# Two of eight blocks of a shared expert computed after the routed tiles, with one register per work item

**Profiler page.** The page is one execution under the profiler, slowest core; times in us unless marked ns, Lnnn a source line. Parts: engine busy times, 40 slices in busy tenths (PEclk is TensorE's granted clock), DMA queues, the critical chain, the costliest instruction groups (busy, mean ns, idle before and its releaser), DMA issues.

```text
span 393.7 us, 7219 instructions
## 1 busy us (share of the span) xinstructions
PE 295.4 (75%) x2620; PEld 184.1 (47%) x2620; DVE 274.0 (70%) x708; ACT 172.8 (44%) x288; POOL 100.3 (25%) x200
## 2 busy tenths in 40 slices
PE   4256888888777678899996989315588884969877
PEld 3113444444434333786676868203354552543535
DVE  6967889989988865488805643135488887687881
ACT  1103367476575565255335676002477665430101
POOL 1135246346342220205731111174300100000000
PEclk9855899999999986689998999855599999888997
DMA  7593456857853022001243666783637655100001
GB/s 246 153 268 100 135 157 217 275 134 228 263 142 109 21 77 97 2 0 53 95 136 118 229 227 215 235 232 93 179 112 208 171 167 163 40 1 0 28 27 53
DMA packets 70306, 53.20 MB, mean 135 GB/s; under 512 B 4864, under 2 KB 67072, under 8 KB 70272
## 3 DMA queue, kind: packets, MB, share of 16 engines
q1 hardware_dynamic: 64640, 41.76, 35.4%
q10 hardware_dynamic: 4096, 6.79, 5.4%
q0 software_dynamic: 1536, 4.20, 3.3%
HBM read 30.90 MB, written 21.63 MB: 133 GB/s over the span
## 4 chain that ended last, share of the span: by engine, by line
PE 43%; DVE 33%; issue 7%; DMA 6%; ACT 5%; POOL 4%; SPq 2%; DVEq 0%; POOLq 0%; ACTq 0%
DVE mx L1571 9%; PE psum L715 4%; PE psum L818 4%; PE psum L832 4%; PE psum L1020 3%; PE psum L664 3%; PE psum L1032 3%; DVE pvT L1920 2%; PE psum L877 2%; DVE rope_ab L1560 2%; PE psum L1122 2%; PE psum L996 2%; PE psum L679 2%; PE psum L805 2%; PE psum L700 2%
## 5 line engine op out<-in xcount | busy, mean ns | idle before, releaser
L1571 DVE TENSOR_REDUCE mx<-psum 128x2 f32<-128x512 f32 x128 | 81.0, 683 | 14.5 <-PE psum L679 13.5
L1163 ACT ACTIVATE prob<-psum 128x1024 f32<-128x1024 f32 x64 | 64.0, 1022 | 43.1 <-PE psum L700 43.1
L679 PE MATMUL psum<-kstk,qstk 64*128 64x256 bf16 x256 | 27.1, 293 | 21.8 <-DVE mx L1571 12.1
L715 PE MATMUL psum<-prob,vt 128*32 128x256 f32 x512 | 37.0, 402 | 4.8 <-ACT prob L1163 3.7
L1343 ACT ACTIVATE prob<-psum 128x1024 f32<-128x1024 f32 x32 | 31.9, 1019 | 13.0 <-PE psum L980 13.0
L475 POOL TENSOR_TENSOR parts<-qk_rest,parts 128x256 bf16<-128x256 f32 (+1 forms) x15 | 13.5, 900 | 55.7 <-ACT parts L1317 52.2
L700 PE MATMUL psum<-qstk,kstk 64*128 64x256 bf16 x256 | 26.2, 292 | 0.8 <-DMA qstk<-mT 0.8
L679 PEld LDWEIGHTS psum<-kstk,qstk 64*128 64x128 bf16 x256 | 9.8, 97 | 35.0 <-DVE mx L1571 23.8
L996 PE MATMUL psum<-prob,vt 128*32 128x128 f32 x512 | 21.7, 292 | 4.5 <-ACT prob L1343 4.5
L805 PE MATMUL psum<-eye,xn 128*128 128x128 f32 x32 | 7.7, 329 | 22.3 <-DVE xn L1855 14.9
L715 PEld LDWEIGHTS psum<-prob,vt 128*32 128x32 f32 x512 | 16.5, 113 | 14.0 <-ACT prob L1163 5.4
(11 more groups left out here) (252 smaller groups left out, 621.8 us busy)
## 6 DMA issues: line engine op xcount, KB each, us to landing
qstk<-stack_scratch SPq DMA_DIRECT2D x32, 256.0 KB, 3.5
stack_scratch<-parts SPq DMA_DIRECT2D x23, 192.0 KB, 2.1
kstk<-key_scratch SPq DMA_DIRECT2D x16, 256.0 KB, 4.3
kstk<-stack_scratch SPq DMA_DIRECT2D x14, 256.0 KB, 6.0
stack_scratch<-parts SPq DMA_DIRECT2D x25, 128.0 KB, 2.1
wup<-in_wup ACTq DMA_DIRECT2D x4, 640.0 KB, 4.6
wdn<-in_wdn ACTq DMA_DIRECT2D x4, 640.0 KB, 6.0
prob<-sorted_x SPq DMA_DIRECT2D x8, 256.0 KB, 4.1
```

The costliest lines, as they stand in the source:

```text
L679: last = nc.tensor.matmul(banks[s][:, nb * D:(nb + 1) * D], qstk[par][rows, pair, nb * P:(nb + 1) * P], kstk[par][rows, pair, :], start=Tr ...
L715: last = nc.tensor.matmul(pv_bank(1)[32 * j:32 * j + 32, g * D:(g + 1) * D], vt[b % 2][:, mb, 4 * t + j, 8:40] if low else vt[b % 2][:, mb ...
L1163: nc.scalar.activation(prob[(b * PAIRS + k) % 3][:], exp_buf(k).rearrange("p a n -> p (a n)"), ACT.Exp, scale=SCALE).then_inc(exp_done, 1)
L1571: nc.vector.tensor_reduce(mx[:, half, :, 4 * s + p4:4 * s + p4 + 1], bank.rearrange("n (b m) -> n b m", b=2), AX_X, ALU.max).then_inc(misc ...
```

**Starting point.**

| | before |
|---|---|
| time, median of 3 runs | 391.71 us (391.51 to 392.6) |
| profiled execution, its own time | 395.81 us |
| span of the profiled execution | 393.7 us |
| TensorE matmul / VectorE / ScalarE / GpSimd busy | 75% / 70% / 44% / 25% |
| matmuls of shared `up` (L818) x32 | 15.0 us busy |
| matmuls of shared `down` (L832) x64 | 15.0 us busy |
| matmuls of `tile_up` (L1020) x124 | 18.0 us busy |
| matmuls of `tile_down` (L1032) x62 | 16.4 us busy |
| transfer `sorted_x` to a tile pair, 256 KB | 4.1 us to landing (median) |
| gather from `sorted_y`, one of 16 | 3.2 us to landing (median) |

**Computes.**

```python
x = x + xattn0(layernorm(x), ctx)                  # A: 16 heads of 8
x = x + ffn0(layernorm(x))                         # B
x = x + xattn1(layernorm(x), ctx)                  # C: 32 heads of 8
x = x + ffn1(layernorm(x))                         # D

def ffn0(h):                                       # h: 1024 tokens x 256
    scores = sigmoid(h @ router.T)                 # 16 experts, two chosen per token
    top2, weights = choose(scores + bias), normalised(scores)
    routed = sum over the two of weight * (relu(h @ w_up[e])**2 @ w_down[e])   # 256 -> 128 -> 256
    shared = relu(h @ shared_up)**2 @ shared_down                              # 256 -> 512 -> 256
    return routed + shared
```

**Patch.**

- The shared expert is computed for blocks 0 to 3, then 4 and 5, and blocks 6 and 7 only after the last tile pair; `add_shared(2)` follows `center(1, 1)`.
- The transposed tile rows are stored backwards, and the address of an item's rows is its number plus its expert, so TensorE reads one register per item, all before the tiles. Buffers share memory anew (`low`), and `gather_buf` leaves out the shared weights.
- `rank()` goes ahead of the last key projection, `expert_weights()` behind the tiles, the first `rest_keys` behind the first tiles, and the last keys are stored one pair earlier.
- The key loads of C for blocks 0 and 1 wait until that block's gathers have landed; block 2's come with its queries.
- In A, the transposes of the row maxima come one spot later (behind `pv`), and VectorE adds the output after the maxima of spot 10. In C, `qT` of block 0 is taken before the norm of block 2.

```diff
+        SHARED_OF = ((0, 4), (4, 2), (6, 2))
...
-        MAXT = {0: {2: (0, 1), 8: (1, 0), 14: (1, 1)}, 7: {}}
-        MAXT.update({b: {6: (b + 1, 0), 14: (b + 1, 1)} for b in range(1, 7)})
+        MAXT = {0: {2: (0, 1), 8: (1, 0), 15: (1, 1)}, 7: {}}
+        MAXT.update({b: {7: (b + 1, 0), 15: (b + 1, 1)} for b in range(1, 7)})
...
-                if n in (2, 6, 10, 13):
+                if n in (2, 6, 10, 12):
...
-            for b in range(SETS):
+            for b in range(2):
+                sp.wait_ge(gathered[b], 32)
                 keys_c_from_dram(b)
             for b in range(NB):
-                if b >= SETS:
+                if b >= 2:
                     keys_c_from_dram(b)
...
             project_keys(2)
+            rank()
             project_keys(3)
-            rank()
...
-                if n in (2, 3, 4):
+                if n in (3, 4):
                     pe.wait_ge(owner_ready, 1)
-                    load_counted(8 * (n - 2), 8 * (n - 1))
+                    experts.extend(counted(mybir.EngineType.PE, 16 * (n - 3), min(16 * (n - 2), TILES)))
...
-                                                xt_all[:, bass.ds(rows[tile], 1), f, :].rearrange("p o n -> p (o n)"),
+                                                low[:, TILES - 1 - tile:TILES - 1 - tile + NE, f * P:(f + 1) * P][:, bass.ds(experts[tile], 1), :
+                                                                                            ].rearrange("p o n -> p (o n)"),
...
-            pe.wait_ge(y_free, 2)
             for n in range(-2, TILE_PAIRS):
+                if n == -1:
+                    pe.wait_ge(y_free, 2)
...
-                if 6 <= n < 10:
-                    load_counted(2 * n + 12, min(2 * n + 14, TILES))
                 if n in (4, 7):
                     turn_keys(2 + n // 7)
+            for n in range(2 * N_SHARED - 2, 3 * N_SHARED):
+                if n >= 2 * N_SHARED:
+                    down(2, n - 2 * N_SHARED)
+                if n + 2 < 3 * N_SHARED:
+                    up(2, n + 2 - 2 * N_SHARED)
...
                     for use in a_uses(b, spot):
+                        if use[0] != "v+wm" or b == NB - 1:
+                            a_use(use, misc(A_AT[use]), A_AT[use])
+                    if spot == 10 and b + 1 < NB:
+                        use = ("v+wm", b)
                         a_use(use, misc(A_AT[use]), A_AT[use])
...
-            expert_weights()
-            rest_keys(0)
             for n in range(TILE_PAIRS + 2):
                 if n < ROW_PAIRS:
                     take_turned(n)
                 if n >= 2:
                     take_tile_y(n - 2)
-                if n in (4, 8, 11):
-                    rest_keys(n // 4 + n // 11)
+                if n in (1, 4, 8, 11):
+                    rest_keys((1, 4, 8, 11).index(n))
+            expert_weights()
             attend_norm(0, 1)
             center(0, 0)
...
             center(1, 1)
+            add_shared(2)
             c_pro(("q", 0))
             c_pro(("xT", 1))
+            c_pro(("qT", 0))
             attend_norm(2, 1)
             center(2, 0)
-            c_pro(("qT", 0))
```

More of the change, by code:

```diff
@@ L119, in build @@
         cb = sb("cb", [P, 1])
-        wup = sb("wup", [P, 2, NCH, INTER])
         wdn = sb("wdn", [P, NCH, D])
@@ L124, in build @@
         rows = sb("rows", [P, 4 * NE + D])
-        xt_all = sb("xt_all", [P, SORTED, 2, P])
-        xnT = xt_all[:, 0:NB].rearrange("p t f n -> p (t f n)").rearrange("p (f n) -> p f n", f=2)
+        low = sb("low", [P, SORTED - 1 + SORTED + NCH, 2 * P])
+        wup = low[:, SORTED - 1 + SORTED:].rearrange("p s n -> p (s n)").rearrange("p (f e i) -> p f e i", f=2, e=NCH)
+        low_flat = low[:, 0:SORTED - 1].rearrange("p s n -> p (s n)")
+        xnT = low_flat[:, 0:2 * TOK].rearrange("p (f n) -> p f n", f=2)
         lgT = sb("lgT", [NE, TOK])
@@ L148, in build @@
         weight = sb("weight", [P, 2, NB])
-        owner = sb("owner", [1, 2, TILES])
+        owner = sb("owner", [1, TILES])
         inv_var = sb("inv_var", [P, NB])
-        owner_i = sb("owner_i", [1, 2, TILES], I32)
+        owner_i = sb("owner_i", [1, TILES], I32)
         hot_t = sb("hot_t", [P, NB, NE])
@@ L155, in build @@
         comb = sb("comb", [P, NB, NE])
-        rel = [sb(f"rel{i}", [P, HALF]) for i in range(2)]
-        act2 = [sb(f"act2{i}", [P, HALF]) for i in range(2)]
+        rel = [low_flat[:, 2 * TOK + i * HALF:2 * TOK + (i + 1) * HALF] for i in range(2)]
+        act2 = [low_flat[:, 2 * TOK + 2 * HALF:2 * TOK + 3 * HALF], sb("act21", [P, HALF])]
         wc = sb("wc", [P, 2, 3 * D])
@@ L305, in tile_xT @@
         def tile_xT(n):
-            return xt_all[:, 2 * n:2 * n + 2].rearrange("p t f n -> p (t f n)")
+            return low[:, 2 * (SORTED - 1) - 2 * n - 1:2 * (SORTED - 1) - 2 * n + 1].rearrange("p t n -> p (t n)")
         def tile_y(n):
@@ L329, in gather_buf @@
         def gather_buf(b, k):
-            return wup[:].rearrange("p f e i -> p (f e i)")[:, (2 * b + k) * D:(2 * b + k + 1) * D]
+            at = (2 * b + k) * D + (2 * b + k >= NB) * (NCH - NE) * INTER
+            return wup.rearrange("p f e i -> p (f e i)")[:, at:at + D]
         def tiles_of(n):
@@ L343, in times_of, with counted @@
             return len([m for m in range(n) if m % depth == r])
-        def counted(which, engine, first, last):
+        def counted(engine, first, last):
             return nc.values_load_multi_w_load_instructions(
-                owner_i[0:1, which, first:last], engines=[engine], min_val=0, max_val=(NE, SORTED)[which] - 1,
+                owner_i[0:1, first:last], engines=[engine], min_val=0, max_val=NE - 1,
                 bass_reorder=False,
@@ L450, in build, with y_banks, shared_rows, shared_width @@
         wm_bank, lg_bank, rank_bank = psum[:, 6, 0:D], psum[:, 7, 0:NB * NE], psum[:, 6, 0:P + NE]
-        def y_banks(y):
-            return psum[:, 2:4, :] if y % 2 == 0 else psum[:, 6:8, :]
+        def y_banks(c):
+            return psum[:, 2:4, :] if c == 0 else psum[:, 7:8, :]
+        def shared_rows(c):
+            first, n = SHARED_OF[c]
+            return slice(first * P, (first + n) * P)
+        def shared_width(c):
+            return SHARED_OF[c][1] * P
         def stack_rows(par, ten, half):
@@ L635, in _ @@
                 store_pair(n)
-                if n in (2, 6, 10, 13):
-                    p = (2, 6, 10, 13).index(n)
+                if n in (2, 6, 10, 12):
+                    p = (2, 6, 10, 12).index(n)
                     sp.wait_ge(k_lo, p + 1)
@@ L763, in a_use @@
                 kind, b = use[0:2]
-                pe.wait_ge(misc_free, u - 3 + banks_of(use))
+                late = any(u == A_AT["v+wm", x] + 3 for x in range(NB - 1))
+                pe.wait_ge(misc_free, u - 3 + banks_of(use) + late)
                 if kind == "max":
@@ L815, in up @@
                     pe.wait_ge(k_raw, n + 1)
-                pe.wait_ge(xt_free, 4 * c + 4)
+                if c == 2:
+                    pe.wait_ge(r_done, TILE_PAIRS - 1 + n % 2)
+                pe.wait_ge(xt_free, sum(SHARED_OF[c]))
                 for f in range(2):
-                    last = nc.tensor.matmul(psum[:, n % 2, :], wup[:, f, NE + g, :],
-                                            xnT[:, f, c * HALF:(c + 1) * HALF], start=(f == 0), stop=(f == 1))
+                    last = nc.tensor.matmul(psum[:, n % 2, 0:shared_width(c)], wup[:, f, NE + g, :],
+                                            xnT[:, f, shared_rows(c)], start=(f == 0), stop=(f == 1))
                 last.then_inc(h_full, 1)
@@ L828, in down @@
                     pe.wait_ge(lg_taken, 1)
-                    pe.wait_ge(slots_ready, 1)
-                for j in range(4):
+                for j in range(SHARED_OF[c][1]):
                     last = nc.tensor.matmul(y_banks(c)[:, j // 2, (j % 2) * D:(j % 2 + 1) * D],
@@ L910, in _ @@
             project_keys(2)
+            rank()
             project_keys(3)
-            rank()
             up(0, 0)
             up(0, 1)
[L915 to L919, removed]
+            experts = []
             for n in range(2 * N_SHARED):
@@ L1007, in turn, with tile_up @@
                     for f in range(2):
-                        last = nc.tensor.transpose(psum[:, 6 + n % 2, (2 * t_ + f) * P:(2 * t_ + f + 1) * P],
+                        last = nc.tensor.transpose(psum[:, 6 + n % 2, (2 - 2 * t_ + f) * P:(3 - 2 * t_ + f) * P],
                                                    tile_x(n)[:, (2 * t_ + f) * P:(2 * t_ + f + 1) * P], eye[:])
                 last.then_inc(t_full, 1)
-            def tile_up(n, rows):
+            def tile_up(n, experts):
                 pe.wait_ge(t_done, min(n + 1, ROW_PAIRS))
@@ L1042, in _ @@
                 if 0 <= n + 1 < TILE_PAIRS:
-                    tile_up(n + 1, rows)
+                    tile_up(n + 1, experts)
                 if n >= 0:
                     tile_down(n, experts)
```

(25 more changed lines are left out.)

**Effect.** Run time went down by 3.3%.

| | before | after |
|---|---|---|
| time, median of 4 runs | 392.15 us (391.51 to 392.67) | 379.89 us (377.18 to 383.48) |
| ratio | | 0.9665, 95% interval 0.9591 to 0.9739 |
| profiled execution: its own time, span | 395.81 us, 393.7 us | 378.31 us, 376.2 us |

The kernel is faster by 12.3 us by the medians. The ratio leaves out one slow run of the kernel after (383.48 us), which its median still counts; by the ratio the gain is 0.0335 x 392.15 = 13.1 us. The two profiled executions lie further apart, by 17.5 us: from the first scores of C to the last addition, where the diff changes little, before took 109.1 us and after 106.4, while six other traces of this study took 108.0 to 110.1. So the difference of the two traces is read only up to C's first scores.

The account below looks back on a forecast made before the run. It took TensorE's shared expert to bound the start of the tiles, with the scatters ahead of the tile loads as next bound. Gains of 5 + 1 + 1 + 3 + 1 + 1 = 12 us, less 1, gave 381 us, between 376.5 and 387.

Parts of the forecast that it names:

- The tiles start 5 us sooner: Between router and first tile: without a shared-expert quarter and two VectorE jobs, the first tile product comes near 206, 5 us sooner.
- the scatters are the next bound: Ahead of the tiles: loads wait for the scatters at 202.98; the earlier rank moves them up by about 1.5 us.
- its slower case: Gap before the tiles: TensorE falls to its lower clock, tiles and moved products take longer, near 394 us; slower: chance 0.04.
- 1 us for contention: Whole kernel: 1 us taken off the summed gain of 12 us.
- One register per item gives 1 us: Among the tiles: fewer register loads may save 1 us.
- the earlier key stores 1 us: Before the first gathers: storing the last keys one pair earlier frees the last result stores by about 1 us.
- The moved quarter of the shared expert fits behind the tiles: While VectorE and TensorE wait 12.9 us for the first gathers: about 7 us of products plus activation latency fit.
- The gathers land 3 us sooner: First block's second gather, beside six key loads: should land in about its median 3.2 us, some 3 us sooner.
- Earlier transposed queries give 1 us: Before the second attention: taking the transposed queries earlier is worth 1 us.
- The first attention gains 1 us: First attention: VectorE waits 9.7 us for TensorE's maxima; the new order removes only part, perhaps 1 us.

**Why the prediction was right on the time and partly wrong on the causes.**

The prediction gave 381 us (376.5 to 387) and the kernel took 379.89. There is no single main cause. The measured outcome is in the main the sum of a shorter way from the router's choice to the first addition of gathered rows, 85.65 us before and 75.72 after in the two traces, and of a new order in the first attention (A), which alone gave 2.6 us (ratio 0.9933, 0.9885 to 0.9980). The largest piece of that way that one edit gives is the waiting of the second attention's (C's) key loads for the gathers: added alone to the kernel before, it brought the first addition from 7.56 to 4.09 us after the first gather and the time down by 3.0 us (ratio 0.9923, 0.9886 to 0.9960). The split of the shared expert, the part that gives the change its name, is worth less: with the split alone undone, the way from the choice to the third tile pair was 1.2 to 2.6 us longer than in the three traces with the split. That kernel took 382.61 us, 2.7 above the kernel after, or 2.0 by the ratios to the kernel before (0.9716 and 0.9665), whose intervals overlap.

Point by point:

- **The tiles start 5 us sooner.** From the router's choice to the first tile product the traces have 35.21 us before and 30.77 after, 4.4 us less, so the sum was near. The reason given, that the scatters are the next bound behind the shared expert, held: TensorE waited 3.93 us for the first load. The loads were issued 25.81 us after the choice in place of 26.94, 1.1 us sooner (forecast 1.5), the transposes started 2.90 us after that (forecast 2.5), and the first product followed 2.06 us later (forecast 1.5). With the split undone, 33.80 us were needed, so 3.0 of the 4.4 us are the split's and the rest belongs to the other moves.
- **What the prediction kept for its slower case happened.** It named, as the way to end slower, a fall of TensorE's clock in the new gap ahead of the tiles. The clock did fall: 0.59 over the first pairs against 1.00 in the kernel without the split. From the first to the third tile pair the kernel after needs 5.71 us and the one without the split 3.85. So 1.9 of the split's 3.0 us went back at once; in two other traces with the split it was 1.1 and 1.2 us. The sum had no term for it beyond 1 us for contention. Against the kernel before the loss is small, however: its clock was at 0.78 over its first tiles, and it needed 5.28 us to the third pair, so the kernel after lost only 0.4 us there. That the kernel before already paid for a fall at this place is luck for the forecast, which did not reckon with it.
- **One register per item gives 1 us, the earlier key stores 1 us.** From the third tile pair to the first gather 37.60 us became 35.14, and 35.23 in a kernel with the split, the key waits and the new order in A all undone: 2.4 us, against 2 forecast. That kernel also keeps the expert weights behind the tiles and the later first key remainder on VectorE, and none of these parts was tried alone, so what each gives stays open.
- **The moved quarter of the shared expert fits behind the tiles.** It did: its last product was done at 246.5 us, and C's first transpose waited for VectorE until 250.2.
- **The gathers land 3 us sooner.** 7.56 us became 4.10, or 3.5 us, and 3.2 to 3.7 us come out of every pair of traces with and without the waits. The mechanism, key loads running beside the gathers, was right. By the Trainium skill (DMA: Bandwidth & Descriptors, "Issuing engines are not separate DMA queues"), transfers that different engines start run on the same 16 DMA engines and interleave. The traces agree: the gathers are issued by GpSimd, the key loads by SyncE, and with both in flight the first two gathers took 7.3 to 7.8 us to be used, without the loads 4.1 to 4.2.
- **Earlier transposed queries give 1 us.** From the first addition to C's first scores 20.37 us became 19.28, and all five traces with this part have 19.2 to 19.3, all three without it 20.3 to 20.4. The part was not tried alone.
- **The first attention gains 1 us because VectorE waits less for TensorE's maxima.** This step failed. VectorE's wait rose from 9.7 to 12.7 us (9.7 to 10.9 in four traces with the old order, 12.3 to 14.3 in four with the new), and a middle block took 15.2 us in either order. The gain lies at the end of A: the transposes of the maxima now stand behind the products with the values, so TensorE no longer stands idle for 1.89 us in front of them. From there to the router's choice the new order gained 1.1 to 1.7 us where the clock stayed at its full level. In two of four traces with the wait the granted clock then fell to its lower level for the rest of A, pairs of exponentials took 3.60 us in place of 2.52, and another 3.7 to 3.9 us were lost; in four traces without the wait the clock did not fall there. The prediction looked at VectorE's wait in the blocks where all engines are busy, not at the one place where TensorE had nothing to do.

Five terms were of about the forecast size, and the first attention was right in sign with a wrong cause and less than half of its size (1 us against 2.6). The pieces measured here sum to 9.9 on the way to the addition, 1.1 from there to C's scores and 2.6 in A, 13.6 us; the forecast was 11, and the times gave 12.3 by the medians and 13.1 by the ratio. So part of the forecast's closeness is luck: the term for A is 1.6 us short, and of the 1 us taken off for contention only the 0.4 us at the first tiles show.

What stays open: how often the clock falls at the end of A. The fall costs more than most parts of this change, and four traces of each order give only a rough share.

**What to carry to other kernels.**

When a big piece of work is moved away, look for the next bound and for what the engine does in the gap that opens: here the first tile product came 3.0 us earlier by the move, and the gap took up to 1.9 of them back through TensorE's clock. A transfer that is needed at once should not be issued beside large ones that are needed 20 us later; one wait on the later transfers gave 3 us. And the same instructions in another order can be worth more than their busy time says (2.6 us here): put work that is ready in front of work that has to wait.

**What the runs showed of the hardware.**

The same idle stretch of 1.89 us of TensorE was followed by half the clock (0.50 and 0.54 over some ten us) in two executions and by the full clock (1.00) in two others; the four kernels have the same code there. By the Trainium skill (TensorE: Matmul & The Clock Gate, "What's actually happening"), the number of matmuls that run at the lower clock at a kernel's start varies from run to run of the same kernel. These traces show a like variation, two against two, in the middle of kernels. In one trace an idle stretch of 1.86 us elsewhere in the first attention was followed by 0.50 as well. The gap of 3.7 to 3.9 us in front of the tiles was followed by the lower clock in all three traces that have it (0.59, 0.77 and 0.77 on average over the first pairs); the gap of 2.3 us that the kernel before has there, in two of three (first to third pair 5.28 and 5.27 us, and 3.83 in the third).

An indirect gather is slowed by plain loads on another queue: 128 rows of 1 KB, two gathers, 4.1 us to their use alone and 7.3 to 7.8 us beside six loads of 256 KB.
